# ScalarE's copies of turned q and k moved within two of the four slots of a local layer's step

**Profiler page.** The page is one execution under the profiler, slowest core; times in us unless marked ns, Lnnn a source line. Parts: engine busy times, 40 slices in busy tenths (PEclk is TensorE's granted clock), DMA queues, the critical chain, the costliest instruction groups (busy, mean ns, idle before and its releaser), DMA issues.

```text
span 2207.6 us, 46106 instructions
## 1 busy us (share of the span) xinstructions
PE 2022.2 (92%) x16760; PEld 1068.2 (48%) x16760; DVE 1605.0 (73%) x1878; ACT 1495.3 (68%) x3202; POOL 926.2 (42%) x864
## 2 busy tenths in 40 slices
PE   7899999999999797999999999878999999999997
PEld 3555555555555342343443434325555555555553
DVE  4787888888788377666666666247878878887884
ACT  4777778777877451665666666647877787778774
POOL 2766666666666120000000000027666666666661
PEclk8999999999999995999999999989999999999999
DMA  4111111111101023010101110011111111111111
GB/s 136 27 25 24 24 24 42 30 35 24 28 20 25 21 94 105 23 45 23 45 25 42 33 35 23 1 36 28 25 24 24 24 44 30 35 27 24 24 25 46
DMA packets 56877, 76.92 MB, mean 35 GB/s; under 512 B 9389, under 2 KB 28673, under 8 KB 56741
## 3 DMA queue, kind: packets, MB, share of 16 engines
q1 hardware_dynamic: 56741, 75.10, 12.8%
HBM read 31.50 MB, written 9.10 MB: 18 GB/s over the span
## 4 chain that ended last, share of the span: by engine, by line
PE 47%; DVE 20%; ACT 18%; issue 11%; POOL 1%; DMA 1%; SPq 1%; DVEq 1%; ACTq 0%; POOLq 0%
PE ps L987 7%; PE psr L950 6%; PE ps L971 6%; ACT pr L1482 5%; DVE psum_e L1094 4%; DVE ss L1116 4%; PE psr L831 4%; PE ps L771 4%; PE ps L721 3%; DVE t L1135 2%; ACT gel L1499 2%; PE psr L785 2%; PE psr L821 2%; ACT L1541 2%; PE psr L801 2%
## 5 line engine op out<-in xcount | busy, mean ns | idle before, releaser
L1310 DVE TENSOR_REDUCE nm<-psr 128x1 f32<-128x640 f32 (+6 forms) x352 | 353.0, 1027 | 142.3 <-PE psr L951 140.9
L1655 POOL TENSOR_TENSOR t<-qkn,rope_n 128x512 f32<-128x512 f32 x256 | 360.3, 1429 | 193.0 <-DVE qkn L1125 193.0
L1642 POOL TENSOR_TENSOR pr<-pr,psum_e 128x512 f32<-128x512 f32 x256 | 260.8, 1040 | 229.2 <-DVE psum_e L1103 229.2
L1482 ACT ACTIVATE pr<-ps,nmax 128x128 f32<-128x128 f32 x1024 | 277.5, 386 | 18.4 <-DVE nmax L1153 18.1
L1470 ACT ACTIVATE prT<-psr 128x512 f32<-128x512 f32 x256 | 139.6, 596 | 195.4 <-PE psr L785 195.4
L1578 ACT ACTIVATE y_in<-ps 128x512 f32<-128x512 f32 x308 | 177.5, 597 | 131.9 <-PE ps L974 111.1
L721 PE MATMUL ps<-wqkv_s,hs 128*128 128x512 f32 x512 | 249.8, 611 | 16.9 <-DVE qkn L1125 8.4
L1661 POOL TENSOR_TENSOR t<-t 128x512 f32<-128x512 f32 x128 | 205.4, 1605 | 123.0 <-DVE t L1135 118.1
L1679 POOL COPY gel<-y_att 128x256 f32<-128x256 f32 x16 | 6.3, 401 | 529.1 <-PE ps L987 529.0
L1578 ACT ACTIVATE t<-ps 128x512 f32<-128x512 f32 (+2 forms) x290 | 144.9, 530 | 113.9 <-PE ps L974 79.5
L1153 DVE TENSOR_REDUCE nmax<-ps 128x8 f32<-128x1024 f32 x128 | 156.2, 1221 | 79.7 <-PE ps L771 79.2
(11 more groups left out here) (190 smaller groups left out, 4081.0 us busy)
## 6 DMA issues: line engine op xcount, KB each, us to landing
vprev<-vown SPq DMA_DIRECT2D x260, 128.0 KB, 2.2
prT<-scratch_q SPq DMA_DIRECT2D x24, 144.0 KB
pr<-scratch_k SPq DMA_DIRECT2D x24, 144.0 KB
wqkv_s<-wqkv SPq DMA_DIRECT2D x4, 768.0 KB, 4.5
qkn<-scratch_q SPq DMA_DIRECT2D x20, 144.0 KB
vown<-scratch_k SPq DMA_DIRECT2D x20, 144.0 KB
oT<-scratch_q SPq DMA_DIRECT2D x20, 144.0 KB
qT<-scratch_k SPq DMA_DIRECT2D x20, 144.0 KB
```

The source lines that it names most:

```text
L1310: dve.tensor_reduce(nm[:, g % 2, heads[0]:heads[0] + len(heads), t], where[:, :, 0:(t + 1) * P] if 2 <= t < 4 else flat, axis=AX, op=ALU.m ...
L1482: last = act.activation(pr[:, u, j, :], ps_s[:, j // 4, (j % 4) * P:(j % 4 + 1) * P], ACT.Exp, bias=nmax[:, u, j:j + 1])
L1642: pool.tensor_tensor(half, half, psum_e[:, b % 2, 1, 4 * h:4 * h + 4].unsqueeze(2).broadcast_to([P, 4, P]), ALU.mult).then_inc(p_norm.sem, 1)
L1655: pool.tensor_tensor(dst, src, tab, ALU.mult).then_inc(t2_done.sem, 1)
```

**Starting point.**

- median of 3 runs: 2214.05 us (2213.69 to 2215.0)
- profiled execution, own time: 2209.51 us
- its span: 2207.6 us
- TensorE (PE) busy: 2022.2 us, 92%
- VectorE (DVE) busy: 1605.0 us, 73%
- ScalarE (ACT) busy: 1495.3 us, 68%
- GpSimd (POOL) busy: 926.2 us, 42%
- chain that ended last: PE 47%, DVE 20%, ACT 18%, issue 11%
- mean granted TensorE clock: 0.97 of full speed

**Reference program.**

```python
x = x + 0.5 * local(layernorm(x));  x = x + global_attn(layernorm(x));  x = x + 0.5 * local(layernorm(x))

def layer(x):                        # twice in each local network
    q, k, v = split(shift_token(x) @ wqkv)          # 8 heads of 64
    q, k = rotary_xpos(l2norm(q) * qs, l2norm(k) * ks)
    o = local_attention(q, k, v)                    # windows of 64 keys, each with the one before
    x = x + o @ wo
    h = layernorm(shift_token(x)) @ w1 + b1
    return x + (a * gelu(g)) @ w2 + b2              # a, g = split(h)
```

**Patch.** In slot 1 the two copies of turned q and k go ahead of the squares. In slot 3 they go ahead of the inverse norms, as they already do in slot 0. Slots 0 and 2 stay.

```diff
                 for s in range(B):
+                    if s == 1:
+                        keep_qk(s)
                     squares(s)
                     if s == 2:
                         seed_scores(2)
@@
                         keep_values(s)
                     if s != 1:
                         keep_outputs(s)
-                    if s < 2:
+                    if s in (0, 3):
                         keep_qk(s)
                     if s == 1:
                         keep_outputs(s)
                     inverse_norms(s)
-                    if s >= 2:
+                    if s == 2:
                         keep_qk(s)
```

**Forecast.** The prediction took a local step to be bound by a chain crossing all engines, not one engine. Slot 3's 0.9 us less slot 1's 0.4 gives 0.5 us a step, 16 us over 32 steps: 2199 us, between 2185 and 2217.

**Effect.** The edit hardly moved the run time (+0.21%).

The changed kernel takes 2217.48 us in the median of 18 runs (2212.43 to 2219.44); the kernel before, in runs between them, 2213.81 us (2207.34 to 2217.66). The ratio is 1.0021, with a 95% interval of 1.0013 to 1.0029: slower by 4.6 us (2.9 to 6.4). The profiled execution took 2218.29 us with a span of 2216.4 us.

A forecast was written before the change was run, and what follows sets the result against it.

The forecast's parts named there:

- 32 steps: Whole kernel: the net gain of 0.5 us a step was counted in 32 steps, giving 16 us.
- Slot 3's 0.9 us: Slot 3: copies moved into ScalarE's idle time ready turned k about 0.95 us sooner; counted as 0.9 us gained.
- TensorE's wait for turned k: Slot 3: TensorE idles 0.91 us until ScalarE has copied turned k; nearly all of this was to go.
- VectorE had 0.7 us of slack ahead of the maxima there: Slot 3: inverse norms and normalising come some 0.45 us later, which VectorE's 0.7 us of slack was to absorb.
- Slot 1's 0.4 us: Slot 1: squares start about 0.95 us later, so VectorE's sum, inverse norms and in-order work behind slip, losing 0.4 us.
- The way named for a slower kernel: Slot 3's later norms delay maxima and exponentials, cancelling its gain; slot 1's loss costs 13 us: 2227 us; chance of slower 0.17.

**Why the prediction was wrong.**

The changed kernel took 2217.5 us, slower than the kernel before, where a faster one was forecast: 2199 us, at most 2217. The main cause: the two moves pull against each other, and the one in slot 1 costs more than the one in slot 3 brings. Slot 1's move alone made the kernel 21 us slower (ratio 1.0093, 1.0071 to 1.0116); slot 3's alone made it some 17 us faster (0.9921, 0.9899 to 0.9943); together they measured 4.6 us slower (1.0021, 1.0013 to 1.0029).

The forecast was a gain of 0.9 us a step in slot 3 less a loss of 0.4 in slot 1, over 32 steps: 29 us less 13 us. (From 2214 us that gives 2198 rather than the 2199 stated, which changes nothing.)

**Slot 3's 0.9 us: the wait was read rightly, and the count stopped one slot too early.** TensorE's wait for turned k did go, and from the exponentials of slot 2 to those of slot 3 it took 1.23 us less in the mean of the 28 full steps, more than the 0.9 forecast. But 0.62 us of it was given back in the next slot, so 0.6 us a step was left, some 17 us in all instead of 29. The step that failed is "VectorE had 0.7 us of slack ahead of the maxima there ... so I count slot 3 as 0.9 us gained". The slack was there, 0.71 us before and none after, but the step looked at what VectorE does before the maxima and not at what stands behind them. There VectorE makes the cosine product, then the rotary sum of that product and GpSimd's sine products, then hn (its product with the LayerNorm's inverse deviation), a copy of v and the sum of the exponentials. GpSimd's sine products follow the normalising, which the later inverse norms moved back by 0.2 us; the cosine product follows the maxima and came 0.65 us sooner (both counted from the slot's squares, means of the full steps). So the cosine product started 2.6 us after the normalising instead of 3.4, just ahead of GpSimd's second sine product instead of 0.8 us behind its start. The pair of sine products took 3.65 us instead of 2.62, VectorE idled 1.16 us at the rotary sum, and hn, the copy of v and the sum of exponentials queued behind it. Two runs show the mechanism. With hn moved ahead of the rotary sum, so that the wait is filled, the changed kernel fell to 2201.2 us, while the same edit left the kernel before at its time (ratio 0.9999). With the cosine product of that slot cut to its half for q, the product fell by 0.54 us, GpSimd's pair by the same 0.54 us, and the kernel to 2200.5 us.

The Trainium skill's page "SBUF — State Buffer", section "Who interferes with whom", says that a VectorE instruction with two SBUF inputs contends with a GpSimd instruction that reads SBUF; its section "Summary: rules for kernel authors" adds that the one issued second is blocked until the first finishes. The trace agrees: VectorE's product, which started 0.05 us ahead, took 1.23 us in the mean, and GpSimd's second product beside it 2.30 us instead of 1.27.

**Slot 1's 0.4 us: the mechanism was right, and the sum was too small.** The squares came two copies later, VectorE's sum of squares waited for them, and slot 1 grew by 0.50 us. Over the 28 full steps that is 14 us, near the forecast's 13. That the loss passes through VectorE's sum is read from the timelines; no run set it apart. The term at fault is "32 steps", which takes all steps to be alike. In the first step of each network nothing of earlier tiles fills the time. In the second network ScalarE stood 5.02 us there waiting for turned q, where it had waited 3.72 us for the squares' own input, and made both copies before row 1's squares. These came 2.7 us later than before in the first network and 2.9 in the second: 5.6 us in both. That brings the 14 to about 20, against 21 measured with slot 1's move alone. With the old order put back in the first two steps of each network only, the changed kernel took 2207.4 us (ratio to the kernel before 0.9966, 0.9953 to 0.9979), by the ratios some 12 us less than without. The traced starts account for 6.4 us of it; the rest goes with a higher granted TensorE clock (0.969 in the mean of the runs against 0.967), whose cause isn't shown.

**The sum.** The full steps together gain 28 x 0.10 = 2.8 us and the first steps lose 5.6. Where a network begins to drain, the give-back of slot 3's move goes on without a gain: the last interval between exponentials took 9.4 us before and 10.4 in the changed kernel's second network and with slot 3's move alone, all at a granted clock of 1.00, which makes 2 us in both networks. (In the changed kernel's first network it took 12.1 us, at 0.86.) Together that is a loss of 4.9 us, against 4.6 (2.9 to 6.4) measured. So close an agreement is partly luck, since the starts differ by 2 to 3 us between kernels with the same order there, and the drain of the first network, from the last exponentials to the last GELU, took 24.5 us at a granted clock of 0.93 and up to 29.4 at 0.71 in kernels with the same work there.

**The way named for a slower kernel** had slot 3 gaining nothing, since later norms would hold back the maxima and exponentials of that slot. That didn't come about: they started sooner, and the hold-up came at VectorE's rotary sum behind the maxima.

**What to carry to other kernels.**

Follow a freed wait past the engine that waited, into the next stage: what it starts sooner may now run beside another engine's work, and a gain counts only if the next stage doesn't give it back: here 0.62 of 1.23 us went. Judge two reorderings in one change apart: here one alone was worth some 17 us and its companion cost 21. When copies that await a long chain go ahead of work that is ready sooner, look at the pipeline's first steps too, where nothing fills the wait.

**What the runs showed of the hardware.**

A VectorE product of two SBUF tensors holds up a GpSimd product for about its own length, and the hold-up is recorded as a longer GpSimd instruction, not as idle time. GpSimd's pair of sine products took 2.62 us in the kernel before; with VectorE's cosine product started just ahead of the second of them it took 3.65 us, and 3.11 us when that cosine product was cut to half. The work of the pair was the same in all three.

It works the other way too: the same cosine product took 1.58 us in slot 3 of the kernel before, where GpSimd's second product had been running for 0.8 us, and 1.22 us in the changed kernel. In one of the changed kernel's 28 full steps GpSimd's second product came first in slot 0: there the cosine product took 2.20 us and the pair its shortest 2.50. In slot 0 VectorE's product otherwise started ahead of the second sine product, before the change as after it: the pair took 3.48 us in the median before and 3.47 after.
